# Turning the expert value product of a fused audio tower, and taking its softmax sums elsewhere

### What is the reference?

```python
gate = softmax(relu(x @ Wg1 + bg1) @ Wg2 + bg2)
top_w, top_i = top_k(gate, 2); top_w = softmax(top_w)
qk = x @ Wqk + bqk                      # q, k: 3 experts x 64
for e in range(3):
    ve = x @ Wv[e] + bv[e]              # e == 0: conv over q, e == 1: 4 global keys and values
    att = einsum('btd,bsd->bts', qe, ke) / 8
    att = softmax(where(s > t, -inf, att))
    ys.append(einsum('bts,bsd->btd', att, ve))
w_e = sum(one_hot(top_i, 3) * top_w[..., None], axis=-2)
combined = (stack(ys) * w_e[..., None]).reshape(B, T, 192)
h = h + combined @ Wp + bp
```

### What does the change do?

The value product is turned: the values (64 features) are the stationary side and the transposed weights (125 tokens) the moving one, and the output is [features, tokens]. Experts 0 and 1 go to the lower and upper 64 output partitions in turn. Expert 2 is alone: its even key tiles go to the lower, its odd ones to the upper half, and the projection adds the two by having its 64 weight rows twice (`wp`). No transpose and no column of ones is left; the softmax sums come from the exponential's accumulator (`accum_out`). The coefficient (`cf`) is applied as the projected products are added to the residual, one expert at a time. `pf` and `p2` become steps of single tiles. The differences of the gated weights (`ws`, second and third group) move from GpSimd to VectorE. The order of steps and the filler products are new too. The diff, without the order's string, bookkeeping of banks and the allocation of two semaphores:

```diff
@@ -140,8 +140,8 @@
         m += [[("fq", PAIR, a), ("qc", 0, a), ("qc", 1, a), ("qc", 2, a), ("ql", 1, a), ("qh", a), ("ql", 0, a)]]
     m += [[("sf", ALONE, j), ("se", ALONE, j), ("px", ALONE, j)] for j in range(TT)]
     m += [[("sf", PAIR, j)] + [k for e in EORDER[1:] for k in (("se", e, j), ("px", e, j))] for j in range(TT)]
-    m += [[("pf", e)] for e in EORDER]
-    return m + [[("o2", 1)], [("o2", 0), ("p2",), ("st",)]]
+    m += [[("pf", ALONE, j), ("p2", ALONE, j), ("p2", PAIR, j)] for j in range(TT)] + [[("pf", PAIR, j)] for j in range(TT)]
+    return m + [[("cf", ALONE)], [("cf", PAIR)], [("st",)]]
 
 
 LETTERS = "abcdefghijklmnopqrstuvwxyzABCDEFGHIJKLMNOPQRSTUVWXYZ!#$%&()*+,-./:;<=>?@[]^_{|}~"
...
@@ -285,10 +287,9 @@
 ACCUMULATED = [k for k in ORDER if k[0] == "ya"]
 
 
-WARMERS = {('xp', 1, 1, 0): 5, ('s1', 0, 1, 3, 0, 1): 2, ('yt', 1, 0): 1, ('s2', 0, 0, 0, 2): 1,
-           ('px', 1, 1): 1, ('s2', 1, 0, 2, 0): 1, ('s1', 1, 1, 5, 1, 0): 1, ('ot', 1): 1, ('yt', 2, 1): 1,
-           ('px', 2, 2): 1}
-EXPERTS = [k[1] for k in ORDER if k[0] == "pf"]
+WARMERS = {('xp', 1, 0, 0): 2, ('px', 1, 2): 5, ('s2', 0, 0, 0, 2): 1, ('s2', 0, 0, 1, 0): 1,
+           ('s2', 0, 0, 0, 0): 1, ('ot', 1): 1, ('sf', 1, 2): 1, ('px', 1, 1): 7}
+EXPERTS = EORDER
 GATED = [k for k in ORDER if k[0] == "xz"]
 
 
...
@@ -334,7 +335,8 @@
             return ctx.enter_context(nc.semaphore(name))
 
 
-        W = sb("W", [KH + 1, NK, W96])
+        W = sb("W", [KH + 1, NK, O_WP])
+        wp = sb("wp", [128, 2, D])
         Cc = sb("Cc", [128, COLS])
         R = sb("R", [P, ROWS])
         idf = sb("idf", [128, 128])
...
@@ -404,14 +406,16 @@
         own_nT = sb("own_nT", [KH + 1, NK, TT, P + 2])
         own_w = sb("own_w", [P, (1 + E) * P * TT * (TT + 1)])
         fcb = sb("fcb", [HD, 1])
-        v2 = sb("v2", [P, NT, E, HD + 1])
+        v2 = sb("v2", [P, NT, E, HD])
+        yf = sb("yf", [128, 2, TT, P])
+        sums = sb("sums", [P, TT, E])
         gt = sb("gt", [P, NT, GH])
         gto = sb("gto", [P, 2, TT, GH])
         gm = sb("gm", [P, E, TT, GH])
         z = sb("z", [P, 12, TT, E])
         zs = sb("zs", [P, 8, TT])
         mf = sb("mf", [P, TT, E])
-        wl = sb("wl", [P, E, 2, TT])
+        wl = sb("wl", [P, 2, TT, E])
 
         heads_pt = pt[:, :].rearrange("p (s h c) -> p s h c", s=PSLOTS, h=HG)
 
...
@@ -655,8 +660,11 @@
             sp.dma_start(W[KH:KH + 1, 1, O_QK:O_V].rearrange("o (n p) -> o n p", n=QKT),
                          cols[:, C_QK:C_FQK].rearrange("(o p) n -> o n p", o=1), allow_slow_non_contiguous=True).then_inc(bias_in, 16)
             sp.dma_start(R[:, :], rows).then_inc(r_in, 16)
-            for sbuf, dram in ((slice(O_PROJ, O_FQK), slice(O_PROJ, O_FQK)), (slice(O_VG, W96), slice(O_FQK + 2 * D, W96 - HD))):
+            for sbuf, dram in ((slice(O_PROJ, O_FQK), slice(O_PROJ, O_FQK)), (slice(O_VG, O_WP), slice(O_FQK + 2 * D, O_WP - HD))):
                 sp.dma_start(W[0:KH, :, sbuf], w96[:, :, dram]).then_inc(wf_in, 16)
+            for to, e, n, part in ((slice(0, KH), 0, 0, slice(0, KH)), (slice(KH, 128), 0, 1, slice(0, 128 - KH)),
+                                   (slice(0, HD), 1, 1, slice(KH - HD, KH)), (slice(HD, 128), 1, 1, slice(KH - HD, KH))):
+                sp.dma_start(wp[to, e, :], w96[part, n, O_WP - HD:W96 - HD]).then_inc(wp_in, 16)
             w_dram = w96[:, :, O_FQK:O_FQK + 2 * D].rearrange("p n (e r c) -> p n e r c", e=E, r=2)
             b_dram = cols[:, C_FQK:C_FC].rearrange("(r c) e -> r e c", r=2)
             for o, e, n, role in ((O_FQK, 0, E, 1), (O_FQK + E * HD, ALONE, 1, 1), (O_FQ, 0, E, 0)):
...
@@ -949,33 +957,30 @@
                         mm = nc.tensor.transpose(d[0:P, c:c + P], own_pt(j)[:, P * i:P * (i + 1)], idf[0:P, 0:P])
                 elif what == "pf":
 
-                    e = key[1]
+                    _, g, j = key
                     for u in range(2):
                         pe.wait_ge(*done("vg", u))
-                    pe.wait_ge(*done("fz"))
-                    for j in range(TT):
+                    n = 2 * (j + 1)
+                    for e in (ALONE,) if g == ALONE else range(2):
                         pe.wait_ge(*done("px", e, j))
-                        n = 2 * (j + 1)
-                        for i in range(n):
-                            mm = nc.tensor.matmul(d[0:P, 128 * j:128 * j + HD + 1], own_turned(e, j)[:, P * i:P * (i + 1)],
-                                                  v2[:, i, e, :], start=(i == 0), stop=(i == n - 1))
-                elif what == "o2":
-
-                    k = key[1]
-                    for e in range(k, k + 2):
-                        pe.wait_ge(*done("pf", e))
-                    for t in range(TT):
-                        mm = nc.tensor.transpose(d[0:KH, P * t:P * (t + 1)], ynf[:, t, KH * k:KH * (k + 1)], idf[0:P, 0:P])
+                    for i in range(n):
+                        for x in range(2):
+                            if g == ALONE and x != i % 2:
+                                continue
+                            e = ALONE if g == ALONE else x
+                            mm = nc.tensor.matmul(d[HD * x:HD * (x + 1), 0:P], v2[:, i, e, :], own_turned(e, j)[:, P * i:P * (i + 1)],
+                                                  start=(i == x if g == ALONE else i == 0), stop=(i >= n - 2 if g == ALONE else i == n - 1))
                 elif what == "p2":
 
-                    for k in sorted(range(NK), key=lambda k: at(("o2", k))):
-                        pe.wait_ge(*done("o2", k))
-                        last = at(("o2", k)) == NK
-                        for j in range(TT):
-                            mm = nc.tensor.matmul(d[0:P, BANK * j:BANK * j + D], yTf[:, k, P * j:P * (j + 1)], W[0:KH, k, O_WP:O_WP + D],
-                                                  start=not last, stop=last)
-                            if last:
-                                mm.then_inc(filled["p2"], 1)
+                    _, g, j = key
+                    pe.wait_ge(wp_in, 64)
+                    pe.wait_ge(*done("pf", g, j))
+                    if g == ALONE:
+                        mm = nc.tensor.matmul(d[0:P, 0:D], yf[:, 1, j, :], wp[:, 1, :], start=True, stop=True)
+                    else:
+                        for x in range(2):
+                            r = slice(HD * x, HD * (x + 1))
+                            mm = nc.tensor.matmul(d[0:P, BANK * x:BANK * x + D], yf[r, 0, j, :], wp[r, 0, :], start=True, stop=True)
                 if (in_ring(key) or what_part(key)) and what not in FILLED_BY_TILE:
                     mm.then_inc(filled[kind(key)], 1)
 
...
@@ -1118,14 +1123,15 @@
                     if n:
                         act.wait_ge(*full("px", EXPERTS[n - 1], j))
                     ins = nc.scalar.activation(own_pt(j), score_columns(ring(("sf", scores_of(e), j))[0:P], e, j), ACT.Exp,
-                                               bias=mf[:, j, e:e + 1])
+                                               bias=mf[:, j, e:e + 1], accum_out=sums[:, j, e:e + 1])
                 elif what == "px" and key[2] in COPIED_BY_ACT:
                     ins = turned_copy(act, key)
-                elif what == "o2":
+                elif what == "pf":
+                    _, g, j = key
                     act.wait_ge(*full(*key))
-                    ins = nc.scalar.activation(yTf[:, key[1], :], ring(key)[0:KH, 0:TT * P], ACT.Copy)
+                    ins = nc.scalar.activation(yf[:, int(g == ALONE), j, :], ring(key)[:, 0:P], ACT.Copy)
                 elif what == "st":
-                    act.wait_ge(*tile_of(done("p2"), 1))
+                    act.wait_ge(*done("p2", PAIR, 1))
                     act.dma_start(out[:, 1], res[:, 1, :]).then_inc(stored, 16)
                 if ins is not None:
                     ins.then_inc(finished[kind(key)], 1)
...
@@ -1190,7 +1196,12 @@
                                                                  Cc[:, w + t:w + t + 1], cv[:, k, half(u)], ALU.mult, ALU.add)
                             if t < TAPS - 1:
                                 then(ins)
-                elif what == "ws" and not key[1]:
+                elif what == "ws" and key[1]:
+
+                    n = key[1]
+                    dve.wait_ge(*halfway(*key))
+                    ins = nc.vector.tensor_tensor(gated(wsum[1], n), gated(W3, n), gated(wsum[0], n), ALU.subtract)
+                elif what == "ws":
                     dve.wait_ge(w3_in[0], 16)
                     then(nc.vector.tensor_copy(gated(wsum[0], 0), gated(W3, 0)))
                     ins = nc.vector.tensor_tensor(gated(wsum[1], 0), gated(W3, 0), gated(wsum[0], 0), ALU.subtract)
...
@@ -1410,22 +1421,32 @@
                                                       negate=True)
                 elif what == "px" and key[2] not in COPIED_BY_ACT:
                     ins = turned_copy(dve, key)
-                elif what == "pf":
-
-                    e = key[1]
```

(67 more changed lines are left out.)

### What does the profiler show before the change?

One profiled execution on the slowest core, in us unless ns is written; L12 is line 12 of the kernel. 1 busy time (PEld: TensorE's weight loads), 2 busy tenths in 40 slices (PEclk: granted clock), 3 DMA queues, 4 the chain that ended last, 5 costly groups with the idle time before them and its releaser, 6 DMA issues.

```text
span 173.2 us, 3313 instructions; the slowest of 8 cores (172.9 to 173.2 us)
## 1 busy us (share of the span) xinstructions
PE 159.0 (92%) x1171; PEld 112.5 (65%) x1171; DVE 112.8 (65%) x251; ACT 90.2 (52%) x149; POOL 51.1 (29%) x94
## 2 busy tenths in 40 slices
PE   7988799999989999998998999999999899899980
PEld 2545599898678757655654564644458675679970
DVE  5289662923694886798899857857145768968130
ACT  3178296048227722746645759877940235484420
POOL 7719438310379311022212105013040415300000
PEclk9999999999999999999999999999999999999999
DMA  4796640000000000000000000000000000000002
GB/s 108 189 276 135 192 90 0 2 0 0 4 2 0 4 0 4 4 9 3 0 7 3 3 7 0 0 9 0 6 0 0 0 0 2 4 0 4 0 0 67
DMA packets 6324, 4.90 MB, mean 28 GB/s; under 512 B 2879, under 2 KB 5992, under 8 KB 6309
## 3 DMA queue, kind: packets, MB, share of 16 engines
q1 hardware_dynamic: 5827, 4.48, 10.4%
q10 hardware_dynamic: 482, 0.21, 0.5%
HBM read 4.33 MB, written 0.36 MB: 27 GB/s over the span
## 4 chain that ended last, share of the span: by engine, by line
PE 71%; DVE 16%; POOL 4%; ACT 3%; issue 3%; POOLq 0%; DVEq 0%; ACTq 0%
PE ps L769 9%; PE ps L869 9%; PE ps L823 6%; PE ps L699 6%; PE ps L846 6%; PE ps L804 5%; PE ps L960 5%; PE ps L690 4%; PE ps L778 4%; DVE mpart L1248 3%; DVE cv L1189 3%; PE ps L949 3%; PE ps L711 2%; PE ps L792 2%; PE ps L727 2%
## 5 line engine op out<-in xcount | busy, mean ns | idle before, releaser
L1077 ACT ACTIVATE pt<-ps 125x750 f32<-125x750 f32 (+2 forms) x42 | 31.7, 797 | 12.6 <-PE ps L846 12.2
L1248 DVE TENSOR_REDUCE mpart<-ps 125x2 f32<-125x750 f32 (+2 forms) x30 | 27.2, 937 | 4.0 <-PE ps L823 2.7
L769 PE MATMUL ps<-hs,ws 128*128 128x376 f32 x108 | 20.4, 342 | 1.7 <-DVE hs L1200 1.1
L1534 POOL TENSOR_SCALAR_AFFINE_SELECT pt<-pt 125x500 f32<-125x500 f32 x16 | 10.1, 639 | 39.6 <-ACT pt L1077 39.6
L769 PEld LDWEIGHTS ps<-hs,ws 128*128 128x128 f32 x108 | 18.4, 188 | 3.5 <-DVE hs L1200 1.8
L823 PE MATMUL ps<-ks,qs 64*125 64x376 f32 (+2 forms) x108 | 17.8, 364 | 0.8 <-ACT pt L1077 0.3
L869 PE MATMUL ps<-pt,vaug 125*32 125x375 f32 (+2 forms) x216 | 17.5, 418 | 0.0
L846 PE MATMUL ps<-qs,ks 64*125 64x376 f32 (+2 forms) x108 | 15.9, 355 | 0.4 <-ACT pt L1077 0.3
L823 PEld LDWEIGHTS ps<-ks,qs 64*125 64x125 f32 x108 | 9.2, 181 | 8.5 <-issue 3.6
L846 PEld LDWEIGHTS ps<-qs,ks 64*125 64x125 f32 x108 | 8.6, 182 | 9.0 <-ACT pt L1077 3.5
L1248 DVE TENSOR_REDUCE m<-ps 125x2 f32<-125x750 f32 (+2 forms) x12 | 10.9, 934 | 4.2 <-PE ps L711 4.2
(11 more groups left out here) (217 smaller groups left out, 306.2 us busy)
## 6 DMA issues: line engine op xcount, KB each, us to landing
W<-w_dram SPq DMA_DIRECT2D x3, 384.0 KB, 8.3
R<-rows_dram SPq DMA_DIRECT2D x1, 626.5 KB
W<-w_dram SPq DMA_DIRECT2D x1, 432.0 KB, 9.8
W<-w_dram SPq DMA_DIRECT2D x1, 312.0 KB
W<-w_dram SPq DMA_DIRECT2D x1, 288.0 KB, 10.2
W<-w_dram SPq DMA_DIRECT2D x4, 72.0 KB
xT<-xt_dram SPq DMA_DIRECT2D x1, 282.8 KB, 4.1
xT<-xt_dram SPq DMA_DIRECT2D x1, 279.8 KB, 8.0
```

What stands on the lines that cost most here:

```text
L769: mm = nc.tensor.matmul(d[:, BANK * s:BANK * s + FCUT], gated(wsum[a], n)[:, k, 128 * s:128 * (s + 1)], hsum[low][:, k, u], start=(k == a ...
L1077: ins = nc.scalar.activation(heads_pt[:, n % PSLOTS, h:h + heads, a:HALF].rearrange("p (k o) c -> p o k c", o=2), ring(key)[0:P, :].rearra ...
L1248: ins = nc.vector.tensor_reduce(dst, ring(key)[0:P, :].rearrange("p (o k c) -> p o k c", o=2, k=pairs)[:, :, :, 0:n], AX.X, ALU.max)
L1534: ins = nc.gpsimd.affine_select(out=diag, in_=diag, compare_op=ALU.is_ge, fill=0.0, base=0, pattern=[[0, HG], [1, P]], channel_multiplier=-1)
```

### How fast was the old version?

| what | value |
|---|---|
| time, median of 3 runs (range) | 175.27 us (175.21 to 175.35) |
| the profiled execution's own time | 174.88 us |
| its span, slowest core | 173.2 us (the eight cores: 172.9 to 173.2) |
| granted TensorE clock, mean of each core | 0.996 to 1.000 of full speed |
| TensorE busy, matmul / weight load | 159.0 us (92%) / 112.5 us (65%) |
| VectorE / ScalarE / GpSimd busy | 112.8 / 90.2 / 51.1 us |
| TensorE's share of the chain that ended last | 71% |
| VectorE's share of that chain | 16% |

### Did it help?

Run time went up by 1.9%.

The changed kernel takes 178.67 us (two runs, 178.54 and 178.79) against 175.29 us in the same sessions: a ratio of 1.0193, 95% interval 1.0168 to 1.0217, so 3.4 us slower.

The account below looks back on a forecast made before the run. The prediction took TensorE to bound the kernel's end. From 175.3 us it took 3.9 for the shorter value product and 1.2 for the end, and added 1.5 for softmax and fillers: 171.7 us, range 169.6 to 174.2.

Parts of the forecast that it names:

- The pace of the product: Value product at the kernel's end: 55 to 65 ns a record, its 72 records taking 4.0 to 4.7 us instead of 8.3.
- Nothing else is on the path there, so I take all of it off the path: End of the kernel: the chain is almost only TensorE, so the value product's whole saving, 3.6 to 4.3 us, counts.
- What is given back to softmax and fillers: Expert block: with sums in exponentials, six ScalarE copies and twelve fillers the softmax chain becomes the limit; 1.5 us lost.
- The end without transposes: Kernel's end: last transposes and their wait go, the projection becomes nine smaller products, over half earlier; some 1.2 us gained.
- The differences on VectorE "count as nothing": Early in the kernel: moving the weight differences to VectorE was counted as no gain or loss.
- the way to slower: VectorE late with two differences while gated products wait, softmax chain plus fillers eating all gain: 176.3 us; chance of slower 0.07.

### Why was the prediction wrong?

**The main cause.** I predicted 171.7 us, range 169.6 to 174.2, and measured 178.67. The change is 1.9% (3.4 us) slower by two losses of like size. Put alone into the old kernel, its expert block costs 1.1% (interval 1.0 to 1.3) and its gated stage 1.0% (0.6 to 1.4). In the expert block the value product at half its time a record buys nothing: most of two of its three groups was TensorE's work during the softmax of the last scores, which takes as long without it, and behind the last exponential, where the third group did stand on the path, the turned product has 48 records instead of 24, with more projection and more additions. In the gated stage TensorE waits 1.6 to 1.8 us for operands that come late, a weight difference on VectorE above all, and behind the wait the granted clock falls on some cores.

**The pace of the product: right, its reason not shown.** I had 55 to 65 ns a record from the attention's column groups; it was 60 ns, and TensorE's busy time for the 72 records went from 8.3 to 5.0 us. I had argued that the two halves of the array overlap. The loads fell to 53 ns a record, and that alone would allow 60 ns.

**"Nothing else is on the path there, so I take all of it off the path": the step that failed.** 3.9 us were counted as gained by the shorter product. The chain of waits named TensorE because TensorE was never idle, not because nothing else took as long. The trace of before had the parallel chain: the first 24 records, 155.24 to 158.07 us, lay over a maximum of 1.72 us and an exponential of 0.89 us that ended at 157.99 us, and the next 24 over a copy and the last exponential up to 160.63 us. With the product alone changed and the old order of the other steps kept, the time rose by 1.43%; TensorE waited 1.84 us where the old product had been, and all eight cores fell in clock, to about half speed on four of them between 160 and 165 us. With eight filler products in these waits and nothing else changed the clock stayed up and the kernel was 0.35% (0.21 to 0.49) slower than before. From the end of the last scores to the last exponential it took 4.46 us, and 4.44 us before. So even at full clock none of the 3.9 us came out. I had also missed that taking experts 1 and 0 in one step puts expert 1's products behind expert 0's transposes: 48 records stood behind the last exponential, 3.17 us in that run and 2.88 us in the changed kernel, where before it was 24 records in 2.57 us and the last 1.0 us of another group. Whether an unpaired product would gain there was not tried.

**What is given back to softmax and fillers: right in kind, too small.** I gave 1.5 us. On a core at full clock the last exponential starts 2.7 us later than before. Of this 1.2 us come from ahead: the last scores start at 154.94 instead of 153.79 us, and 12 records of the product (1.0 us) and a filler (0.4 us) are new in the work ahead of them. Another 1.4 us come between the last maximum and its exponential, which follow within 0.03 us before and are 1.46 us apart now (158.22 and 159.68 us); the last 0.1 us lies between that exponential and the next. The seven fillers before the first transposes hold TensorE 1.62 us after the last scores are made, though the exponential that these transposes need had ended by 155.4 us, and ScalarE has these transposes' copy and one more exponential ahead of the one that matters. Without the 12 fillers the last exponential started 1.4 us earlier, but the clock fell to 0.50 and the kernel was at 1.0220 (1.0195 to 1.0245) against 1.0193 (1.0168 to 1.0217), no faster. An exponential's sum is a further record of 0.20 us on ScalarE and lengthened each on the chain by 0.10 us, from 0.88 to 0.98 us: small beside the rest.

**The end without transposes: right that they go, wrong that 1.2 us come of it.** I had the transposes of the result and the wait before them gone and the nine smaller products of the projection equal in sum to the old ones, over half of them earlier. From the start of the last exponential to the last VectorE instruction the kernel takes 9.37 us, before 9.38 us. Gone are 1.5 us of transposes and wait, and 0.8 us of the second product group. Come are 1.1 us of projection, since all nine products stand at the end and take 2.44 instead of 1.32 us, 0.3 us of product, 0.2 us of transposes of the weights, and 0.7 us of additions with the waits between them. The work that TensorE could have done in its waits, the products of expert 0 and 1 for the first two tiles and their projections, stands behind the last exponential. Part of that is the banks of PSUM, as it was before, when expert 1's own products filled the wait: the last scores hold four of eight until the last exponential, and the transposes of expert 0's second tile, whose weights had been ready since 159.7 us, are given one of them and start at 163.51 us. VectorE ends with four additions of 0.42 us, 1.65 us in all, where three took 0.94 us; I had left that out. One gain I had not seen: from the last addition to the end of the span it is 2.95 us instead of 4.07 us, with one tile stored at 168.3 us, well ahead of the other two.

**The differences on VectorE "count as nothing": wrong.** I had named a late VectorE only as the way to slower, with a chance of 0.07 and an end at 176.3 us, which had no fall of the clock in it. It was half of the loss, together with the stage's new order: TensorE's wait for a difference, 1.6 to 1.8 us, and a granted clock of 0.57 for 3 us behind it on the slowest core, which left that core 1.8 us behind its neighbour at 42 us. With the differences alone put back on GpSimd the loss went from 1.93% to 1.53%, so the move is worth 0.4% and the rest of the stage's 1.0% (0.6 to 1.4) belongs to its order and fillers. Which single step of it does the harm was not tried.

**The parts do not combine freely.** The old gated stage in front of the changed rest mended that stage and lost 1.2 us in the attention, ending at 1.0181. I read this as each half of an order merged fitting the state in which the half before it leaves the engines; no run shows that by itself.

### What carries over to other kernels?

An engine that is 92% busy and stands on the chain of waits for most of its length may still be hiding a second chain of nearly the same length: before counting a shorter operation as gained, take it out of the timeline in thought and see what its successor waits for then. If that is another engine, the gain is a wait, and on TensorE a wait can cost more than its own length when the granted clock falls behind it. Count, too, how much of the operation stands behind the last wait after the change: grouping it differently can move work there. So work that is ready has to be moved into the wait together with the shortening, and the banks it needs planned for it; fillers here only kept the loss small.

### What did the runs show of the hardware?

The granted clock fell behind waits of under 2 us. In the kernel with the turned product alone no wait of TensorE after 155 us was longer than 1.84 us on the two cores read, yet TensorE, busy for 1.7 to 2.0 of the 4 us from 156 us on, was granted 0.52 to 0.72 over the next 4 us there; with fillers in the waits it was busy for 3.44 of these 4 us and kept 1.00. Whether a given core falls behind the same wait varies: at 20 to 26 us of the changed kernel core 6 did behind 1.81 us and core 3 did not behind 1.80 us, and the time is that of the slowest core, so a stall that trips one core in eight is paid in full.

Two column groups of 64 gave 60 ns a record with 125 moving columns in float32, four of 32 gave 58 ns with 125 to 375 columns. The second is 250 columns on average in 58 ns, twice the rate of the full-width fillers (512 columns in 0.23 us), so there the groups overlap. The first, 125 columns in 60 ns, is no faster than the fillers, so it does not show an overlap.
